# Two-layer graph attention on eight cores: k's first product ahead of q's, and q's in two halves of 256 queries

**Trace summary.** The page is one execution under the profiler, slowest core; times in us unless marked ns, Lnnn a source line. Parts: engine busy times, 40 slices in busy tenths (PEclk is TensorE's granted clock), DMA queues, the critical chain, the costliest instruction groups (busy, mean ns, idle before and its releaser), DMA issues.

```text
span 307.4 us, 6469 instructions; the slowest of 8 cores (302.6 to 307.4 us)
## 1 busy us (share of the span) xinstructions
PE 281.1 (91%) x2180; PEld 187.9 (61%) x2180; DVE 239.6 (78%) x647; ACT 227.3 (74%) x554; POOL 105.3 (34%) x80
## 2 busy tenths in 40 slices
PE   7889998999999989679999798999899999989990
PEld 7658664767665567357676445744676745555670
DVE  1296899975889888985769858689667689999894
ACT  3547879969698975876678959359668799977842
POOL 0392968121177316294328004012213400122031
PEclk9959999999999999989999976899999999999997
DMA  6992197783292580583207728006524705627402
GB/s 138 281 185 97 33 243 172 179 187 108 55 237 63 130 200 26 136 210 74 70 2 159 183 60 210 5 3 155 122 68 101 174 3 119 157 61 181 140 0 102
DMA packets 18688, 37.12 MB, mean 121 GB/s; under 512 B 4320, under 2 KB 10208, under 8 KB 18656
## 3 DMA queue, kind: packets, MB, share of 16 engines
q1 hardware_dynamic: 18656, 36.72, 48.9%
HBM read 12.06 MB, written 1.57 MB: 44 GB/s over the span
## 4 chain that ended last, share of the span: by engine, by line
PE 57%; ACT 11%; DVE 11%; issue 7%; SPq 6%; DMA 5%; POOL 1%; ACTq 0%; DVEq 0%; POOLq 0%
PE ps_work L689 23%; PE ps_s L796 12%; PE ps_work L804 8%; ACT minus_s L938 7%; SPq L478 6%; PE ps_work L835 5%; PE ps_work L823 5%; DVE minus_s L1036 3%; DMA moved_probs<-swapped 3%; ACT turned_probs L952 2%; DVE swapped L1068 2%; DMA turned_probs<-in_x_turned_dram 2%; PE ps_work L853 1%; POOL xT_lo L580 1%; ACT xT_hi L930 1%
## 5 line engine op out<-in xcount | busy, mean ns | idle before, releaser
L938 ACT ACTIVATE minus_s<-minus_s,minus_max 128x512 f32<-128x512 f32 x192 | 137.4, 717 | 39.6 <-DVE minus_max L1036 35.8
L1036 DVE CUSTOM_DVE_ANT_0 minus_s<-ps_s,bias 128x512 f32<-128x512 f32 x192 | 123.1, 683 | 44.1 <-PE ps_s L796 33.4
L796 PE MATMUL ps_s<-k_sb,q_sb 32*128 32x512 f32 x384 | 70.7, 662 | 1.7 <-DVE minus_max L1036 0.9
L804 PE MATMUL ps_work<-ident,minus_s 128*128 128x128 f32 x416 | 60.0, 279 | 6.2 <-ACT minus_s L938 3.4
L804 PEld LDWEIGHTS ps_work<-ident,minus_s 128*128 128x128 f32 x416 | 47.4, 142 | 27.4 <-issue 12.7
L1068 DVE STREAM_TRANSPOSE swapped<-minus_s 128x512 f32<-128x512 f32 x88 | 57.2, 684 | 3.1 <-ACT minus_s L938 3.1
L952 ACT ACTIVATE turned_probs<-ps_work 128x512 f32<-128x512 f32 x91 | 53.2, 585 | 3.5 <-PE ps_work L804 3.4
L796 PEld LDWEIGHTS ps_s<-k_sb,q_sb 32*128 32x128 f32 x384 | 22.1, 190 | 24.6 <-issue 13.5
L938 ACT ACTIVATION_READ_ACCUMULATOR minus_s<-minus_s,minus_max 128x1 f32 x192 | 36.8, 192 | 0.0
L576 POOL TENSOR_SCALAR bias<-raw 128x512 f32<-128x512 f32 x8 | 15.4, 1927 | 31.1 <-DMA raw<-in_adj_dram 19.1
L835 PE MATMUL ps_work<-moved_probs,v_sb 128*32 128x256 f32 x352 | 22.9, 404 | 2.6 <-DMA moved_probs<-swapped 2.6
(11 more groups left out here) (100 smaller groups left out, 353.6 us busy)
## 6 DMA issues: line engine op xcount, KB each, us to landing
moved_probs<-swapped SPq DMA_DIRECT2D x176, 128.0 KB, 2.5
raw<-in_adj_dram SPq DMA_DIRECT2D x7, 512.0 KB, 5.0
x_rows<-in_x_dram SPq DMA_DIRECT2D x2, 768.0 KB, 9.1
out_dram<-x_rows SPq DMA_DIRECT2D x8, 192.0 KB, 1.9
turned_probs<-in_x_turned_dram SPq DMA_DIRECT2D x3, 256.0 KB, 6.1
scratch<-in_x_turned_dram SPq DMA_DIRECT2D x1, 768.0 KB, 6.7
turned_probs<-in_L_gnn_Wv_dram SPq DMA_DIRECT2D x1, 576.0 KB, 9.5
x_rows<-in_L_gnn_Wo_dram SPq DMA_DIRECT2D x1, 576.0 KB, 9.6
```

Of the source, the lines that this page charges most:

```text
L796: pe.matmul(ps_s[:, t % GH, :], q_sb[rows, g, P * c:P * c + P], k_sb[rows, g, :], start=True, stop=True, tile_position=(HD * h, 0)).then_i ...
L804: mm = pe.transpose(to[:, P * kc:P * kc + P], probs[:, t // GH % HELD, t % GH, P * kc:P * kc + P], ident[:])
L938: act.activation(probs[:, t // GH % HELD, t % GH, :], minus_s[:, t // GH % HELD, t % GH, :], ACT.Exp, bias=minus_max[:, b % RING, c, h:h + ...
L1036: dve.tensor_tensor_reduce(minus_s[:, t // GH % HELD, t % GH, :], ps_s[:, t % GH, :], bias[:, 2 * half + c, :], -1.0, BIG, ALU.add, ALU.mi ...
```

**Old kernel.**

| what | value |
|---|---|
| time, median of 3 runs | 307.6 us (307.07 to 307.7) |
| the profiled execution's own time | 309.31 us |
| its span, slowest core (core 3) | 307.4 us |
| spans of the eight cores | 302.6 to 307.4 us |
| busy PE / DVE / ACT / POOL | 281.1 / 239.6 / 227.3 / 105.3 us |
| chain that ended last: PE / ACT / DVE / issue | 57% / 11% / 11% / 7% |
| mean granted TensorE clock, core 3 | 0.960 of full speed |

**Task.**

```python
q = (x @ Wq.T).reshape(b, n, 12, 32)
k = (x @ Wk.T).reshape(b, n, 12, 32)
v = (x @ Wv.T + bv).reshape(b, n, 12, 32)
scores = einsum('bqhd,bkhd->bhqk', q, k) * scale + (adj + adj)
scores = where(any(scores != 0, -1, keepdims=True), scores, -inf)
p = nan_to_num(softmax(scores, -1))
x = layernorm(x + einsum('bhqk,bkhd->bqhd', p, v).reshape(b, n, h) @ Wo.T + bo)
```

**Modification.** k's product is made first and takes over the way of starting while x arrives; the loads of the two weight pieces change places. q's product is made as two products of 256 queries. The second half stands behind wave 0 on TensorE, and its copy behind the first exponential on ScalarE. Wave 0 waits for the first half's copy, wave 2 for the second's.

```diff
-FIRST_STEPS = [("q", 0), ("k", 0), 0, 1, 2, 3]
+FIRST_STEPS = [("k", 0), "first half of q", 0, "second half of q", 1, 2, 3]
...
-        pieces = [(wq0, 0, one, q_raw), (wk0, 1, one, k_raw), (wv0, 2, every, v_raw),
+        pieces = [(wk0, 1, one, k_raw), (wq0, 0, one, q_raw), (wv0, 2, every, v_raw),
...
-                    sp.wait_ge(first_lo_out.sem, 1)
+                    sp.wait_ge(first_lo_out.sem, 2)
                     load_weight(5)
...
-            def first_query_product(ps_job):
+            def first_key_product(ps_job):
...
-                    pe.matmul(ps_job, w_hi[:, 0, t, 0:P], xT_hi[:, t, :], start=(t == 0), stop=False)
+                    pe.matmul(ps_job, w_hi[:, 1, t, 0:P], xT_hi[:, t, :], start=(t == 0), stop=False)
...
+            def half_query_product(half):
+
+                at = (HALF * half, HALF * half + HALF)
+                if half == 0:
+                    pe.wait_ge(first_lo_out.sem, 2)
+                mm = products(seat("q", Unit(0, 0), 0)[:, at[0]:at[1]], [cols(t, 0, (0, P)) for t in (w_hi, w_lo)],
+                              [cols(t, at) for t in (xT_hi, xT_lo)], 0, 1)
+                mm.then_inc((first_queries_ready if half == 0 else job_ready["q"]).sem, 1)
...
             def score(unit, wave):
                 g, c = wave // C, wave % C
+                in_halves = g == unit.layer == unit.graph == 0
+                if c == 0 and in_halves:
+                    pe.wait_ge(first_queries_out.sem, 1)
+                elif c == (C // 2 if in_halves else 0):
+                    pe.wait_ge(job_out["q"].sem, job_out["q"].at(unit, g + 1))
                 if c == 0:
-                    pe.wait_ge(job_out["q"].sem, job_out["q"].at(unit, g + 1))
                     pe.wait_ge(job_out["k"].sem, job_out["k"].at(unit, g + 1))
...
+            def half_query_copy(half):
+
+                at = slice(HALF * half, HALF * half + HALF)
+                ready, left = (first_queries_ready, first_queries_out) if half == 0 else (job_ready["q"], job_out["q"])
+                act.wait_ge(ready.sem, 1)
+                act.activation(q_sb[:, 0, at], seat("q", Unit(0, 0), 0)[:, at], ACT.Copy, scale=q_scale[0])\
+                    .then_inc(left.sem, 1)
...
+                elif isinstance(step, str):
+                    half_query_copy(int(step.startswith("second")))
```

More of the change, by code:

```diff
@@ L258, in two_layer_graph_attention @@
         raw_loaded, first_rows_loaded = signal("raw_loaded", 2 * DMA), signal("first_rows_loaded")
+        first_queries_ready, first_queries_out = signal("first_queries_ready"), signal("first_queries_out")
         scored = signal("scored", SLOTS_OF_UNIT)
@@ L346, in first_steps @@
         def first_steps():
-            return [step if step in range(GH) else (step[0], Unit(0, 0), step[1]) for step in FIRST_STEPS]
+            return [(step[0], Unit(0, 0), step[1]) if isinstance(step, tuple) else step for step in FIRST_STEPS]
         def last_jobs():
@@ L373, in take @@
                 until[seat], holder[seat] = freed, (kind, unit, i)
-            for n, step in enumerate(first_steps()):
-                if not isinstance(step, int):
-                    take(*step, n - 100)
+            take("k", Unit(0, 0), 0, -100)
+            take("q", Unit(0, 0), 0, -99)
             slots_before = [0]
@@ L706, in first_query_product @@
                 for t in range(G):
-                    pe.matmul(ps_job, w_lo[:, 0, t, 0:P], xT_hi[:, t, :], start=False, stop=False)
+                    pe.matmul(ps_job, w_lo[:, 1, t, 0:P], xT_hi[:, t, :], start=False, stop=False)
                 for t in range(G):
                     pe.wait_ge(job_out["x"].sem, t + 1)
-                    mm = pe.matmul(ps_job, w_hi[:, 0, t, 0:P], xT_lo[:, t, :], start=False, stop=(t == G - 1))
+                    mm = pe.matmul(ps_job, w_hi[:, 1, t, 0:P], xT_lo[:, t, :], start=False, stop=(t == G - 1))
                 return mm
+            def half_query_product(half):
[5 more added lines that the diff above has]
+                mm.then_inc((first_queries_ready if half == 0 else job_ready["q"]).sem, 1)
             def job(kind, unit, i, part, ps_job):
@@ L723, in job @@
                     m = "qk".index(kind)
-                    if kind == "q" and i == unit.layer == unit.graph == 0:
-                        mm = first_query_product(ps_job)
+                    if kind == "k" and i == unit.layer == unit.graph == 0:
+                        mm = first_key_product(ps_job)
                     else:
                         pe.wait_ge(job_out["x"].sem, job_out["x"].at(unit, G))
[L728 to L731, removed]
+                        pe.wait_ge(w_pool_out.sem, 5 + m if unit.layer else 1 + m)
                         mm = products(ps_job, [cols(t, m, (P * i, P * i + P)) for t in w],
@@ L878, in _ @@
                     score(Unit(0, 0), 0)
+                elif isinstance(step, str):
+                    half_query_product(int(step.startswith("second")))
                 elif not isinstance(step, int):
@@ L1213, in _ @@
                         split_weight(2)
-                else:
-                    job(*step)
             units(unit)
```

**Outcome.** About level: a run takes 0.46% more time than it did.

The changed kernel takes 309.71 us, median of 20 runs (307.88 us the lowest), against 308.14 us for the kernel before, timed beside it. The ratio is 1.0046 with a 95% interval of 1.0026 to 1.0066: about 1.4 us slower.

A forecast was written before the change was run, and what follows sets the result against it. The prediction took the serial waits of the first 15 us (product, copy, first scores) as the bound there, with TensorE leading the chain afterwards. Of 1.3 us gained it kept 1.1: 307.6 - 1.1 = 306.5 us, range 305.5 to 307.5.

The forecast's parts named there:

- k's copy takes the slot at 11.68: ScalarE at the start: k's copy would start at 11.68 us, where q's did before, instead of 13.79.
- The product of half the queries: TensorE after k's product: half the columns, 1.05 us of matmuls ending near 12.7 us; copy 0.4 us, ending near 13.1.
- Wave 0 was forecast 1.3 us earlier: First scores on TensorE: they would start about 1.3 us earlier, after the first half of q is copied near 13.1 us.
- The second half of q costs nothing on the path: Its 1.05 us fits TensorE's waits for VectorE's minima and Wv; its 0.4 us copy fits ScalarE's later 3.47 us idle.
- The forecast that 1.1 us would last to the end: From v's products on: 1.1 us, taken between 0.65 and 1.3, carries through because TensorE leads the chain.
- its account of the way: VectorE's minima, its split of Wv and v's first product come 1.3 us sooner; up to 1.5 us can pass on.
- GpSimd's gate: ScalarE waits for GpSimd's split, which rests on DMA arrivals and releases it near 22.9 us whatever the first scores do.
- stay put or move with the work: TensorE's half-speed stretch at v's product: fixed in time, about 0.65 us of gain survives; moving with the work, 1.3 us.
- its strongest way to the other side: Altered TensorE idle time draws a longer half-speed stretch over v's products, eating the gain: 308.3 us; chance of slower 0.09.
- the smaller gain of 0.65 us: What survives at v's product if the half-speed stretch stays put and 1.3 us more of it runs at half speed.
- The feared way: A longer half-speed stretch over v's products, 1.3 us of full-speed work taking twice as long: 308.3 us; chance of slower 0.09.

**Why the prediction was wrong.**

The prediction was 306.5 us, 1.1 us faster than before. The kernel became about 1.4 us slower (ratio 1.0046, interval 1.0026 to 1.0066).

**The cause.** The change makes k's first product twice. The function that starts while x arrives makes all nine matmuls and ten warm-up matmuls in each call; the loop that calls it runs once for each part of a job, and k's jobs have two parts (`PARTS = {"q": 1, "k": 2, ...}`) where q's have one. On the slowest core the product is complete at 10.96 us and is then made again until 15.3. With the loop cut to one call and all else of the change kept, the kernel is faster than before, by 0.62% (interval 0.31 to 0.93%), about 1.9 us. With the product made twice in the kernel before, and nothing else changed, it is 1.16% slower (0.70 to 1.63%). With the warm-up matmuls taken out of the repeat it is level, 1.0010 (0.9983 to 1.0037).

**The step that failed: "k's copy takes the slot at 11.68".** Before, q's product came first and its copy started at 11.68 us; the prediction put k's copy there. It stood at 15.33 us on the slowest core. The step assumed that k's product costs what q's had cost in the same place. The diff showed the new body of the function but not the loop around it, and the loop stood in the kernel, with PARTS beside it. As a mean over the cores the repeat delays the first scores (wave 0) by 4.07 us (12.89 against 16.96 us), so their start moved 2.7 us back instead of 1.3 us forward.

**What was right, once k's product is made once.** The product of half the queries was estimated at 1.05 us and its copy at 0.4 us; they took 1.05 and 0.38 us. Wave 0 was forecast 1.3 us earlier; it starts 1.38 us earlier. The second half of q costs nothing on the path: VectorE's split of Wv begins 3.75 us behind wave 0 with it and 3.73 us behind without. Undoing the halves alone takes the gain away (ratio 1.0047 against 0.9938). The forecast that 1.1 us would last to the end came out low, as 1.9 us did (interval 1.0 to 2.9 us), and its account of the way was not right. Of the 1.38 us, 0.36 us is lost before v's first product, because VectorE's split of Wv takes longer (2.41 us against 1.89); 0.68 us is won behind it, because less of that stretch runs at half speed. Wave 3, the fourth group of scores, starts 1.69 us earlier.

**GpSimd's gate.** ScalarE's fifth exponential waits for GpSimd's split of the rest of Wq and Wk. The prediction let this hold ScalarE to about 22.9 us whatever the start did. With k's product made once that is so: the fifth exponential starts at 22.44 us (22.69 before), on seven of eight cores behind GpSimd, and the start's gain passes through v's products. In the change as made the gate no longer binds on any core; VectorE's minima hold ScalarE until 24.51 us. The gate absorbs nothing of a late start, since TensorE's chain runs beside it: where wave 0 was made 3.94 us late in the kernel before, wave 3 was 3.94 us late.

**The clock.** The prediction let the half-speed stretch of TensorE stay put or move with the work; its strongest way to the other side was a longer one. Its 308.3 us for that only adds up from the smaller gain of 0.65 us (307.6 - 0.65 + 1.3); from the gain of 1.3 us it would be 307.6 us. On average the stretch became shorter. Before, the granted clock falls to 0.50 (1.2 GHz of 2.4) on every core at 16 to 20 us, after waits of TensorE on either side of wave 0 (0.78 and 0.89 us on core 3), and stays there for 6.83 us. In the change it is 2.13 us, and none on four cores. The mean granted clock of all cores, over the 18 runs of the ratio, is 0.974, against 0.966 in the other two sets of runs of the kernel before.

What shortened it is the work behind wave 0. With half a product that nobody reads put there in the kernel before, and nothing else changed, the stretch fell from 6.83 to 2.56 us and wave 3 started 0.68 us earlier. With k's product made once and q's product whole, so that nothing stands behind wave 0, it was 5.12 us, against 2.56 us with the halves. The Trainium skill puts it this way ("TensorE: Matmul & The Clock Gate", What's actually happening): "the default state is throttled, and activity releases the throttle." The traces agree in that less time is spent at half speed when work fills the idle time, 2.56 us against 6.83.

This explains how the change, with wave 0 late by 2.69 us, had wave 3 late by only 1.61 us. From v's first product to wave 3 a core that keeps full speed takes 9.5 us, in every kernel that has such a core; the mean was 11.33 us before and 10.43 us in the change. So 0.90 us of the 1.08 us is the clock. The rest lies between wave 0 and v's first product (5.96 us before, 5.76 in the change), where its cause was not isolated. The feared way did occur on one core: core 4, the slowest of the change's profiled execution, stayed at half speed for 6.83 us, from 22.45 us on, and took 12.21 us from v's first product to wave 3.

**What to carry to other kernels.**

When a special case is moved from one kind of job to another, follow it through every loop and table keyed by that kind: a repeat that overwrites the same sum changes no value and shows only in the instruction counts and as a longer wait in front of the copy. Count the instructions of the change before costing them. A good order can be hidden under such a slip, so undo the slip before judging the order: here it turned 1.4 us of loss into 1.9 us of gain.

**What the runs showed of the hardware.**

The length of one VectorE instruction, the split that makes the low part of Wv (128x1152, two inputs in SBUF), swings from 1.35 to 2.93 us with what GpSimd does beside it. In the kernel before it took 1.35 us on core 3, where it began at 18.26 us, 0.04 us ahead of a GpSimd operation. That one then took 2.63 us, where the same shape had taken 1.47 us. GpSimd's two rows on that timeline:

```profile
14.99 1.47 POOL L547 TENSOR_TENSOR w_hi<-x_rows,one_col 128x768 fp32r<-128x768 f32 x1 [1.97 <-DMA x_rows<-in_L_gnn_Wq_dram]
...
18.30 2.63 POOL L547 TENSOR_TENSOR w_hi<-oT,one_col 128x768 fp32r<-128x768 f32 x1
```

In the change, on core 4, it began at 20.57 us, 0.40 us behind a GpSimd operation, and took 2.62 us:

```profile
20.17 1.82 POOL L549 TENSOR_TENSOR w_lo<-oT,w_hi 128x768 fp32r<-128x768 f32 x1
...
21.94 3.16 POOL L574 TENSOR_TENSOR bias<-raw 128x512 f32<-128x512 f32 x2
```

In both cases the one that started first kept its time, and the other took longer. The Trainium skill states such a rule ("SBUF — State Buffer", Who interferes with whom): a VectorE instruction with two SBUF inputs contends with a GpSimd instruction that reads SBUF, and the shared ports are an exclusive lock. The trace agrees: 2.62 us is close to the 1.42 us that GpSimd's operation still had to run plus 1.35 us, the shortest that the split took, 2.77 us together. With k's product made once the split is held on every core and takes 2.41 us on average against 1.89 before, so v's first product starts only 1.0 us earlier (19.20 against 20.22) where the split began 1.35 us earlier (16.65 against 18.00).

Work without use kept the clock up, but it brought the following work forward only where it ended before the wait it stood in. Half a product behind wave 0 delayed v's first product by 0.09 us and brought wave 3 forward by 0.68 us. Ten warm-up matmuls of 128 columns in front of v's first product, 2.2 us, held full speed on all eight cores and delayed that product by 1.06 us, as much as they saved.
